# One more wait of GpSimd ahead of each scattered group in a graph layer

## What was changed

Before each group that it scatters in step k, GpSimd waits until `turned_ps_ready` is 3(k - 1) + 1: TensorE has turned the source rows of step k - 1. The order of GpSimd's instructions stays as it was.

```diff
                 if is_list(k):
                     gather_dst(STEPS[k][1])
                 for i in SCATTERS.get(k, ()):
+                    pool.wait_ge(turned_ps_ready, 3 * (k - 1) + 1)
                     if first_of_list(i):
 
                         for u in range(SLOTS):
```

## What the kernel has to compute

```python
src_, tgt = x[src], x[dst]
h   = relu(concat([src_, tgt, edge_attr]) @ W1 + b1)
msg = h @ W2 + b2
w   = sigmoid(concat([msg, edge_weight]) @ Wa + ba)
s   = segment_sum(msg * w, dst, num_segments=100000)
out = layernorm(x + s)          # over the 128 columns of each row
```

## Where the time went without the edit

| | |
|---|---|
| median of 3 runs (lowest to highest) | 631.87 us (631.87 to 634.37) |
| the profiled execution: its time, its span | 634.74 us, 633.0 us |
| busy: VectorE, GpSimd, ScalarE, TensorE | 501.0, 439.3, 419.9, 417.8 us |
| GpSimd: scatters, 120 of 1047 ns | 125.7 us |
| GpSimd: source gathers of list and near steps | 121.5 + 72.6 us |
| GpSimd: destination gathers | 118.1 us |

### One profiled run, no edit

One profiled execution on the slowest core, in us unless ns is written; L12 is line 12 of the kernel. 1 busy time (PEld: TensorE's weight loads), 2 busy tenths in 40 slices (PEclk: granted clock), 3 DMA queues, 4 the chain that ended last, 5 costly groups with the idle time before them and its releaser, 6 DMA issues. The chain is left out here.

```text
span 633.0 us, 8118 instructions
## 1 busy us (share of the span) xinstructions
PE 417.8 (66%) x1882; PEld 280.0 (44%) x1882; DVE 501.0 (79%) x1628; ACT 419.9 (66%) x1072; POOL 439.3 (69%) x445
## 2 busy tenths in 40 slices
PE   1577879575976778495946758386764686868820
PEld 0354455354553636353534635264443364646510
DVE  6799898989789899788695888958796788685650
ACT  0138499884956796685983767668785778648730
POOL 6777764454777777777777777777777657777071
PEclk9997899888977998698996978877995989789955
DMA  5975888599599699798699498779599589795531
GB/s 138 295 260 161 314 303 316 175 350 314 187 328 303 219 324 351 238 319 284 201 320 348 136 319 282 229 264 327 184 305 353 174 254 353 260 271 187 131 112 39
DMA packets 95360, 161.80 MB, mean 256 GB/s; under 512 B 14443, under 2 KB 64724, under 8 KB 95311
## 3 DMA queue, kind: packets, MB, share of 16 engines
q1 hardware_dynamic: 81359, 133.41, 61.8%
q0 software_dynamic: 13952, 27.87, 15.8%
HBM read 102.90 MB, written 59.16 MB: 256 GB/s over the span
## 5 line engine op out<-in xcount | busy, mean ns | idle before, releaser
L842 ACT ACTIVATE nodes<-nodes,sc 128x128 f32<-128x128 f32 (+1 forms) x433 | 172.5, 485 | 0.0
L740 POOL DMA_INDIRECT out<-stash,row_idx x120 | 125.7, 1047 | 55.3 <-issue 51.3
L970 PE MATMUL hid_ps<-turned,w 128*128 128x512 f32 x294 | 158.1, 680 | 4.2 <-ACT turned L823 4.1
L723 POOL DMA_INDIRECT rows_src<-x,src_list x120 | 121.5, 1013 | 49.2 <-issue 34.1
L732 POOL DMA_INDIRECT rows_dst<-x,dst_list x120 | 118.1, 984 | 48.0 <-issue 36.0
L823 ACT ACTIVATE turned<-turn_ps 128x512 f32<-128x512 f32 x147 | 79.4, 590 | 101.7 <-PE turn_ps L944 48.4
L1252 DVE BATCH_NORM_STATS2 stats<-nodes 128x6 f32<-128x256 f32 (+1 forms) x347 | 130.9, 420 | 9.0 <-DMA nodes<-x 9.0
L980 PE MATMUL msg_ps<-w2x,hid 128*128 128x129 f32 x392 | 65.1, 319 | 47.5 <-ACT hid L828 47.5
L723 POOL DMA_INDIRECT rows_src<-x,src_near x76 | 72.6, 955 | 28.5 <-issue 22.6
L970 PEld LDWEIGHTS hid_ps<-turned,w 128*128 128x128 f32 x294 | 60.5, 221 | 66.6 <-issue 57.9
L980 PEld LDWEIGHTS msg_ps<-w2x,hid 128*128 128x128 f32 x392 | 58.4, 228 | 52.1 <-ACT hid L828 52.0
(11 more groups left out here) (124 smaller groups left out, 540.5 us busy)
## 6 DMA issues: line engine op xcount, KB each, us to landing
nodes<-x SPq DMA_DIRECT2D x59, 704.0 KB, 7.2
out<-nodes SPq DMA_DIRECT2D x59, 704.0 KB, 4.2
attr_in<-edge_attr SPq DMA_DIRECT2D x49, 256.0 KB
near_dst<-line SPq DMA_DIRECT2D x19, 256.0 KB, 7.2
near<-x SPq DMA_DIRECT2D x6, 704.0 KB, 9.2
out<-near SPq DMA_DIRECT2D x6, 704.0 KB, 8.6
near_x<-x SPq DMA_DIRECT2D x16, 256.0 KB
near_x<-x SPq DMA_DIRECT2D x20, 192.0 KB
```

Source lines behind the costliest of these rows:

```text
L723: pool.indirect_dma_start(out=rows_src[:, k % RING, j, :], out_offset=None, in_=x[:, :], in_offset=bass.IndirectOffsetOnAxis(ap=idx[:, j:j ...
L740: pool.indirect_dma_start(out=out[:, :], out_offset=bass.IndirectOffsetOnAxis(ap=column(row_idx, i, j), axis=0), in_=stash[:, list_slot(i) ...
L842: return act.activation(row, row, ACT.Identity, scale=sc[0:parts, b % 2, 0, col:col + 1], bias=sc[0:parts, b % 2, 1, col:col + 1])
L970: last = pe.matmul(hid_ps[:], w1[:, c, :], turned[:, c, :], start=(c == 0), stop=(c == 2))
```

## Forecast, written ahead of the run

GpSimd's issue of indirect DMAs was taken as the bound from 150 us on; 631.87 us plus 10.2 us of holds less 3 us for VectorE gave 639.0 us, range 632 to 645, with 0.69 on slower by over 0.5%.

## On the chip

The kernel now needs 2.4% more time.

The changed kernel took 647.15 us in the median of 10 runs (644.61 to 652.34), against 631.87 us (629.62 to 634.41). The ratio is 1.0242, with a 95% interval of 1.0209 to 1.0274: slower by 15.3 us. The profiled execution of the changed kernel took 649.29 us and its span is 647.4 us; that of the kernel before is 633.0 us, so 14.4 us are to be found between the two traces.

A forecast was written before the change was run, and what follows sets the result against it.

The forecast's parts named there:

- 10.2 us of holds: Scatter steps: sum of the forecast holds, 6.9 us at step 17, 0.3 at 23, 2.2 at 29, 0.8 at 35.
- 3 us that VectorE would win back: VectorE catches up while GpSimd is held, which may take some 3 us off the time.
- GpSimd is the bound from 150 us on: GpSimd issues indirect DMAs one behind the other, about 1.0 us busy and 0.3 us between two, 28 per three steps.
- The two gaps after 495 us: GpSimd's waits of 1.61 and 5.64 us for TensorE, expected to move along rather than absorb the delay.
- the scatters of step 17 are held by 6.9 us: Step 17: scatters started at 201.93; turn of step 16 started at 208.25 and took 0.60, so a 6.9 us hold.
- the later holds: Scatters of steps 23, 29 and 35: held by 0.3, 2.2 and 0.8 us, read from the trace before.
- step 32 isn't held: Scatters of step 32, paired like 26, 38 and 43 to 46: would not be held.
- the strongest other case: Gaps at 495 us absorb holds, later writes free the gathers' queue: 631.5 us or a little below; no chance of its own.

## Looking back

### Why the prediction was wrong: direction right, size half of what came

The prediction was 639.0 us with a range of 632 to 645; 647.15 us were measured. The main cause of the measured outcome is the one that was forecast: GpSimd issues gathers and scatters without a gap, the new wait leaves it idle until TensorE has turned a step's source rows, and what it loses so is not made up for. In the trace of the changed kernel the first scatters of seven steps were held for 18.0 us, one of them in the place of an older wait of 3.4 us; the remaining 14.6 us stand beside the 14.4 us by which the span grew. With the wait at step 17 alone the kernel took 642.22 us, 9.4 us more, for one hold of 7.6 us; with the wait everywhere else 639.12 us, 6.3 us more, for 7.6 us of holds; with the same 30 waits for a turn one step older, none of which holds, 632.42 us. The kernel before, run beside these three, took 632.81 us.

Two terms of the prediction's sum failed, and it took both to leave the range. It forecast 10.2 us of holds less 3 us that VectorE would win back, so 7.2 us. The holds from step 23 on came to 7.0 us in place of 3.3, and nothing was won back. With 1.0 us more at step 17, and 0.2 us less from steps 13 and 14, which the prediction did not pair (holds of 2.6 and 0.6 us, less the older wait of 3.4), that is 14.7 us. What is left to the 15.3 us of the medians is smaller than their spread.

Point by point:

- That GpSimd is the bound from 150 us on and no gap wins a hold back: right. The two gaps after 495 us in which it waits for TensorE moved by 13.6 and 13.4 us and became 0.4 us shorter together. They moved along with TensorE's late turns, as the prediction expected.
- That the scatters of step 17 are held by 6.9 us: nearly right, 7.9 us in the changed kernel. The scatter starts 0.28 us past the end of the turn, which the term left out, and GpSimd had 7.6 us to wait for that end, not 6.9.
- That the later holds are 0.3, 2.2 and 0.8 us at steps 23, 29 and 35, and that step 32 isn't held: undersized, and in size the larger miss. Steps 23, 29, 32 and 35 were held for 2.0, 3.3, 1.2 and 0.5 us, 7.0 in place of 3.3. Not because step 17 had been held: with step 17 left out they were 7.6 us. The 0.28 us at each of the four make 1.1 of the 3.7 us; the rest is looked at below.
- That VectorE catches up during the hold and takes some 3 us off: wrong, and the one term with no row behind it. The hold of 7.6 us at step 17 alone cost 9.4 us, with an interval of 7.3 to 11.5; 4.6 us lie below it. From 200 to 209 us, which takes in the hold, VectorE (the third busy time) was as busy as before. The kernel before, then the changed one:

```profile
200.00:209.00 9.00, 8.24 (x28) 3.66 (x28) 7.64 (x21) 2.21 (x7) 6.87 (x8) 0.98 1.03 372
200.00:209.00 9.00, 8.24 (x33) 4.10 (x32) 7.58 (x20) 2.54 (x7) 0.78 (x2) 1.00 0.89 320
```

  Behind the hold it had less to do for a while: at 237.51 us it had waited 5.82 us for TensorE's messages of step 18, whose rows came late. In the kernel before no wait of over 2.5 us stands in its timeline between 190 and 300 us.

```profile
237.51 0.16 DVE L1445 TENSOR_TENSOR logit<-msg_ps,lin 128x4 f32<-128x4 f32 x1 [5.82 <-PE msg_ps L981]
```
- That, in the strongest other case, gaps after 495 us absorb the delay and writes that start later leave the gathers a freer queue: neither was seen. The gaps gave back 0.4 us. A hold of 7.1 us behind the scatters of step 17, which leaves these scatters as early as they were, cost 5.6 us (3.0 to 7.9), and the hold of 7.6 us ahead of them 9.4 us (7.3 to 11.5), so no gain from later writes shows.

The prediction read each later hold from one execution. How long after GpSimd's arrival at the scatters (the end of the DMA before and the usual 0.3 us) TensorE's turn of step k - 1 ended, in the one profiled execution of each kernel; a minus sign means that the turn had ended before, and where the wait stands the hold is 0.28 us longer than the figure:

| kernel, us at step | 17 | 20 | 23 | 29 | 32 | 35 |
|---|---|---|---|---|---|---|
| before | 6.9 | -0.4 | 0.3 | 2.2 | -2.2 | 0.8 |
| changed | 7.6 | -1.8 | 1.7 | 3.0 | 0.9 | 0.2 |
| wait at step 17 alone | 7.3 | 1.7 | -1.1 | 2.9 | -1.2 | 1.7 |
| wait at all steps but 17 | 6.9 | -0.4 | 1.7 | 3.4 | 1.1 | 0.3 |
| wait for step k - 2 | 7.3 | -0.4 | 0.2 | 2.3 | -1.9 | -0.5 |
| hold behind the scatters of step 17 | 8.8 | -0.5 | 1.9 | 2.9 | -0.9 | 0.3 |

At step 23 the four kernels that are not held there show -1.1 to 1.9 us, so the 1.7 us of the changed kernel lie within what differs between executions, and so does its step 35. At step 29 the same four show 2.2 to 2.9 us and the two that are held 3.0 and 3.4. At step 32 the four have 0.9 to 2.2 us to spare, and the two are short by 0.9 and 1.1.

For step 32 the rows show most of how it came about. At step 32 the wait is for the turn of step 31. In the kernel before that turn ended 23.4 us after GpSimd began the source gathers of step 30 (361.00 to 384.40), and GpSimd reached the scatters after 25.6 us: 2.2 us to spare, so no hold was forecast. In the changed kernel the turn ended after 26.1 us (373.87 to 399.95), and GpSimd was there after 25.2. TensorE between the two turns, kernel before, from its timeline:

```profile
370.30 0.66 PE L944 MATMUL turn_ps<-band,rows_src 128*128 128x128 f32 x4 [3.79 <-DMA rows_src<-x,src_list]
374.18 1.12 PE L949 MATMUL turn_ps<-band,rows_dst 128*128 128x128 f32 x4 [3.23 <-DMA rows_dst<-x,dst_list]
...
377.67 2.87 PE L970 MATMUL hid_ps<-turned,w 128*128 128x512 f32 x6
```

and the changed kernel:

```profile
383.59 1.12 PE L945 MATMUL turn_ps<-band,rows_src 128*128 128x128 f32 x4 [5.30 <-DMA rows_src<-x,src_list]
388.59 1.11 PE L950 MATMUL turn_ps<-band,rows_dst 128*128 128x128 f32 x4 [3.89 <-DMA rows_dst<-x,dst_list]
...
392.07 4.00 PE L971 MATMUL hid_ps<-turned,w 128*128 128x512 f32 x6
```

The destination rows were turned 14.7 us after the gathers of step 30 began, not 13.2, and the six matmuls of the hidden layer took 4.00 us, not 2.87. Together these are 2.6 of the 2.7 us. For the matmuls the granted clock gives the reason: busy time, granted clock and DMA share of the stretches of the six matmuls and of the turns ahead of them, before,

```profile
374.00:377.50 3.50, 3.32 (x16) 3.32 (x17) 1.77 (x5) 1.91 (x5) 2.89 (x3) 0.50 0.96 312
377.60:380.50 2.90, 2.90 (x9) 1.46 (x8) 1.76 (x5) 2.81 (x9) 2.07 (x3) 0.94 0.58 169
```

and in the changed kernel:

```profile
388.50:392.00 3.50, 3.41 (x16) 3.41 (x17) 0.00 (x0) 2.00 (x5) 2.58 (x4) 0.50 0.23 64
392.00:396.00 4.00, 4.00 (x9) 1.73 (x8) 1.76 (x5) 3.91 (x12) 3.09 (x4) 0.67 0.51 177
```

PEclk is the third number from the right in each. Behind its two idle times TensorE works at 0.50, the lower of its levels (1.2 GHz), in both kernels; in the kernel before it is at 0.94 for the hidden layer, close to the full 2.4 GHz, in the changed kernel at 0.67. It had idled 9.2 us there and not 7.0. At this step the other four kernels fall in line: the same matmuls took 3.61 us behind 9.8 us of idle time with the wait at all steps but 17, and 2.84 to 3.09 us behind 4.9 to 7.3 us in the three besides the kernel before that are not held from step 23 on. That longer idle time is the cause of the lower clock is not shown by this, and it is no rule: at step 27 of the kernel with the wait at all steps but 17 they took 2.95 us behind 12.8 us of idle time. What the rows do show is that slower matmuls and later destination rows made the turn late and the scatter held. Why the destination rows came 1.5 us later stays open.

Over whole executions TensorE's mean granted clock was 0.838 to 0.844 in the twelve of the changed kernel and 0.847 to 0.859 in the 22 of the kernel before that were run beside the other kernels, and its busy time in the profiled ones 421.8 us against 417.8. No run here holds the clock fixed, so how much of the growth of the later holds comes by way of it stays open.

The Trainium skill, "DMA: Bandwidth & Descriptors", in "Anatomy of one DMA — SWDGE (gpsimd) path", states that DMA engines do not wait on semaphores and that any semaphore wait happens on the issuing sequencer before dispatch. By that a wait meant for a scatter holds all that GpSimd issues behind it. This case's trace agrees: in the hold of 8.22 us at step 17 GpSimd issued no gather either, and the source rows of step 18 were asked for at 220.14 us, not at 212.19.

### What to carry to other kernels

A wait in the queue of an engine that issues without gaps was paid in full here within the noise, whether a scatter or a gather stood behind it (7.6 us cost 7.3 to 11.5, 7.1 us cost 3.0 to 7.9): work out when the awaited event comes and when the engine would be there, and add up the differences. Take these differences from more than one execution: where event and arrival lie within 2 or 3 us of each other, a single trace can show "no hold" at a step that will be held, as it did at step 32, with 2.2 us to spare. Add the time from the event to the next instruction, 0.28 us at each hold of the changed kernel. Don't take anything off for slack of another engine unless a row shows that the engine has something to do in the hold.

### What the runs showed of the hardware

TensorE's granted clock had a part in one hold of GpSimd: behind 9.2 us of idle time in place of 7.0, the same six 128x512 matmuls took 4.00 us in place of 2.87, at a granted clock of 0.67 in place of 0.94, and this is 1.1 us of the time by which a scatter step, with 2.2 us to spare before, became a held one. Elsewhere the same matmuls took 2.95 us behind 12.8 us of idle time, so the length of the idle time alone doesn't give theirs. And waits that are met when GpSimd reaches them had no price that could be measured: 30 more of them gave 632.42 us against 632.81, with an interval from 2.3 us less to 1.7 us more.
